# Combine weights spread over SBUF by DMA instead of by TensorE, and a third PSUM pair for the up products

## The chip, the core and the metric

The kernel runs on one core of one Trainium2 chip. The metric is the device time of one execution in microseconds (us); the runs' median is compared. The engines are TensorE (PE in the profile; its weight loads are PEld), VectorE (DVE), ScalarE (ACT), GpSimd (POOL) and SyncE (SP), which here only issues DMAs.

## What is computed

A gated cross-attention block, then a gated mixture of experts. x is 4 batches of 256 tokens of width 128; each batch attends to 1601 context rows.

```python
x = x + tanh(g_xattn) * xattn(layernorm(x), ctx)      # softmax over 1601 keys, one head of 128
h = layernorm(x)
# router: 16 experts in 4 groups; best 2 groups by the sum of their two best; best 4 experts in them
scores  = sigmoid(h @ w_gate.T)
combine = one_hot(idx) * w / (w.sum() + 1e-6)         # 1024 tokens x 16 experts, 4 non-zero a row
g = silu(einsum('th,efh->tef', h, w1_e)); u = einsum('th,efh->tef', h, w3_e)   # hidden width 64 each
routed = einsum('tef,ehf,te->th', g * u, w2_e, combine)
shared = swiglu(h, w1_s, w3_s, w2_s)                  # hidden width 128
x = x + tanh(g_ffn) * (routed + shared)
```

All experts are computed for all tokens; the combine weight scales the hidden values of an expert. Everything is float32. Most products are made as three fp32r matmuls of a high and a low part (`product`, L887 to L894).

## The kernel before

Tokens stand in 8 tiles of 128. The attention runs batch by batch, two query tiles each: scores into PSUM, a chunk maximum on VectorE, exponentials on ScalarE, 13 key tiles turned in seven pairs (copied out by ScalarE or VectorE) and multiplied with the context. The work of one batch is interleaved with the scores of the next; every engine's order is written out by hand, and semaphores tie the engines together. Each engine runs its list strictly in order.

The FFN works on transposed activations: features on partitions, 512 tokens (a half, two batches) as columns. It has 18 steps, 9 a half: step 0 and step 9 are the shared expert, the other 16 ("routed") take two experts each, expert 2k on partitions 0 to 63 and 2k+1 on 64 to 127. A step i is:

- TensorE, `up(i)`: three matmuls into h1, three into h3 (PSUM, two buffers each).
- ScalarE, `silu_of(i)` (L509): silu of h1 into SBUF.
- VectorE, `gate(i)` (L787 for shared, L790 for routed): silu times h3. For a shared step the result is z.
- VectorE, `combine(i)` (L800), routed steps only: gated times spread, where spread is the combine weight of each token, equal on the 64 partitions of an expert.
- ScalarE, `z_high(i)` (L515), and POOL, z_lo (L416), whose inputs z and z_hi lie in SBUF: the two parts of z, for all but the last two steps.
- TensorE, `down(i)`: three matmuls into the half's accumulator, issued three steps behind `up` (LAG = 3).

spread is made by TensorE: `spread_weights(i)` (L1041) multiplies `combT` (comb turned, 512 columns) with a selector `sel`, a 0/1 matrix of 1024 columns, into one of two PSUM banks (`ps_t`). The selector is made on POOL in `xn`'s place by a fill and two affine selects (L395 to L400), which stand ahead of `w_low(0)` (L381) in POOL's order, and is cast by VectorE (L850).

The combine weights themselves come from VectorE's router, parts 0 to 3 for each half (L711 to L760). Part 3 writes `comb`: high part in columns 0 to 15, low part in 16 to 31, the rest zero from a memset at the start. `turn_comb(h)` turns it into `ps_t` on TensorE (L1005), `move_comb(h)` copies it to `combT` on ScalarE (L519). For the second half router(1, 0) and (1, 1) follow combine(5), and router(1, 2) and (1, 3) follow gate(7), combine(7) and an early gate(8); turn_comb(1) follows up(10) and waits for combine(8).

Batch 3 is late: `residual(3)` (L670), `norm_y(3)` (L683), `turn_y(3)` and `yT_low(3)` run between the first steps of the FFN. `attention_scale` (L660 to L663) is a chain of tiny VectorE instructions; w_high (L632) casts an FFN weight to its high part and `w_low` subtracts it on POOL. `rsqrt` (L366) on POOL makes the reciprocal deviations.

SP's queue carries all loads, the last of them w2T, issued when w_low(0) is done, and then the four output stores.

Of the kernel before, what the change touches and what calls it, by code (L numbers as in the profile page):

```python
# [29 lines left out]
P = 128  # L30
D = 128
BATCHES = 4
# [33 lines left out]
SPLIT_RING = 4  # L66
LAG = 3

TURN_Y3 = 4
LOGITS3 = TURN_Y3 + 1  # L70
WARM = (8, 2, 1)
# [8 lines left out]
def build(nc, x, ctxT, ctxN, ctxTail, wq, wk, wvT, wgT, w1T, w3T, w2T, g_xattn, g_ffn, outT):  # L80
    with ExitStack() as stack:
# [56 lines left out]
        combT = sb("combT", [P, TOKENS], F32R)  # L138
        sel = sb("sel", [P, EXPERTS * HIDDEN], F32R)
# [24 lines left out]
        sel_raw = xn[:, :, :].rearrange("p a b -> p (a b)")  # L164
# [23 lines left out]
        s_sel = sem("s_sel")  # L188
# [45 lines left out]
        s_spread = sem("s_spread")  # L234
# [70 lines left out]

        def pieces(i):
# [8 lines left out]
        def _(sp):  # L315
# [31 lines left out]
            sp.dma_start(w_raw[:, 0, :], w2T).then_inc(l_w[2], 16)  # L347
            for n in range(PIECES * HALVES):
# [7 lines left out]
        def _(pool):  # L356
# [39 lines left out]
            pool.wait_ge(s_fill, 3)  # L396
            nc.gpsimd.affine_select(out=sel3, in_=sel3, compare_op=ALU.not_equal, fill=1.0, base=0,
                                    pattern=[[-1, EXPERTS], [0, HIDDEN]], channel_multiplier=1).then_inc(s_fill, 1)
            pool.wait_ge(s_fill, 4)
            nc.gpsimd.affine_select(out=sel3, in_=sel3, compare_op=ALU.not_equal, fill=1.0, base=-EXPERTS,  # L400
                                    pattern=[[-1, EXPERTS], [0, HIDDEN]], channel_multiplier=1).then_inc(s_fill, 1)
# [21 lines left out]
        def _(act):  # L423
# [59 lines left out]
            def exp_logits(h):  # L483
                act.wait_ge(s_logit_sb, QT * (h + 1))
                if h >= 1:
                    act.wait_ge(s_comb, h)
# [15 lines left out]
            def silu_of(i):  # L502
# [3 lines left out]
                if i >= 2:  # L506
                    act.wait_ge(s_z, i - 1)
                for m in pieces(i):
                    nc.scalar.activation(silu[i % 2][:, m], h1[i % 2][:, m], ACT.Silu).then_inc(s_silu, 1)  # L509
# [7 lines left out]
            def move_comb(h):  # L517
                act.wait_ge(s_combT, h + 1)
                nc.scalar.copy(combT[:, h * HTOK:(h + 1) * HTOK], ps_t[:, 0, :]).then_inc(s_combT_sb, 1)  # L519
# [44 lines left out]
            for i in range(2, STEPS):  # L564
                if i == TURN_Y3:
                    move_y(3)
                silu_of(i)
                if i == LOGITS3:

# [612 lines left out]
```

## Time and profile before

| | us |
|---|---|
| Median of the runs (124.25 to 124.98) | 124.84 |
| Profiled execution, span from first to last instruction | 123.1 |
| Attention, up to the turn of the first weights | 0 to 75 |
| FFN with the last of batch 3 and the second router | 75 to 100 |
| FFN, steps 11 to 17 | 100 to 118 |
| End: last down products, finish, store | 118 to 123 |

The profile describes one execution. Busy time is what an engine spends in instructions, waits within an instruction included: a VectorE instruction that is held by something shows as a long one, not as idle time. "Idle before" an instruction is the engine's wait ahead of it, with what ended it. TensorE's matmuls overlap, so their recorded length is greater than the distance between them. The granted clock of TensorE was 1.00 (2.4 GHz) in nearly every slice. POOL's spans are rough.

### The profile page before, as it was taken

The page shows a single profiled execution, that of the slowest core. Times are in us where ns is not written, and L with a number is a line of the kernel's source. Part 1 is how long each engine was busy: PE and PEld are TensorE (multiplying, and loading weights), DVE is VectorE, ACT ScalarE, POOL GpSimd, SP SyncE. Part 2 cuts the span into 40 slices and gives each one's busy share as a digit, 9 for nine tenths or more (in the row PEclk, how much of TensorE's full clock was granted, in tenths as well). Part 3 has the DMA queues.
Part 4 walks back from the last instruction along what each step waited for, and adds up shares of the span by engine and source line. Part 5 has one row for each costly group of instructions (what it writes and reads, how often), then busy time and mean ns, then how long its engine had stood idle before and what let it go on. Part 6 is the DMA issues. An engine that isn't in the chain of part 4 may idle for free.

```text
span 123.1 us, 1927 instructions
## 1 busy us (share of the span) xinstructions
PE 112.3 (91%) x584; PEld 94.7 (77%) x584; DVE 92.9 (75%) x259; ACT 65.7 (53%) x144; POOL 50.2 (41%) x45
## 2 busy tenths in 40 slices
PE   5989989979969999999999998969998969999990
PEld 5879968949959889798988887848875748888860
DVE  2678878808998639896799994898999958766442
ACT  4255997476359182747583335328954265644500
POOL 2241903199934806230250230182453547566400
PEclk9999999999999999999999999999999999999999
DMA  3997699950033000000000000000000000020002
GB/s 105 334 367 235 258 413 426 409 204 7 0 66 134 0 0 0 0 0 0 5 0 0 0 3 0 0 0 0 5 0 0 0 0 3 0 88 3 5 0 85
DMA packets 4067, 9.71 MB, mean 79 GB/s; under 512 B 852, under 2 KB 2520, under 8 KB 4056
## 3 DMA queue, kind: packets, MB, share of 16 engines
q1 hardware_dynamic: 3768, 9.45, 20.7%
q10 hardware_dynamic: 288, 0.13, 0.4%
q8 instruction: 5, 0.08, 0.2%
q14 instruction: 6, 0.05, 0.1%
HBM read 9.06 MB, written 0.52 MB: 78 GB/s over the span
## 4 chain that ended last, share of the span: by engine, by line
PE 37%; DVE 33%; DMA 11%; issue 7%; ACT 7%; POOL 2%; DVEq 1%; ACTq 0%
DMA cT<-in_ctxT 9%; PE ps_x L962 6%; PE ps_s L892 5%; PE ps_s L894 5%; PE ps_s L893 5%; DVE attn_scale L663 4%; DVE chunk_max L637 3%; PE ps_x L946 3%; DVE y L683 3%; DVE stats L599 2%; PE ps_x L1041 2%; DMA x_sb<-in_x 2%; PE ps_x L1062 2%; POOL rstd L366 2%; PE ps_x L1064 2%
## 5 line engine op out<-in xcount | busy, mean ns | idle before, releaser
L962 PE MATMUL ps_x<-pT,cN 128*128 128x256 f32 (+1 forms) x104 | 26.9, 381 | 0.2
L416 POOL TENSOR_TENSOR z_lo<-probs,z_hi 128x512 fp32r<-128x512 f32 x11 | 14.2, 1293 | 13.9 <-ACT z_hi L515 13.9
L962 PEld LDWEIGHTS ps_x<-pT,cN 128*128 128x128 f32 (+1 forms) x104 | 17.7, 190 | 2.0 <-issue 0.7
L452 ACT ACTIVATE probs<-ps_s,neg_max 128x800 f32<-128x800 f32 (+2 forms) x21 | 14.6, 705 | 4.1 <-DVE neg_max L643 3.9
L946 PE MATMUL ps_x<-ident,probs 128*128 128x128 f32 (+1 forms) x104 | 16.0, 274 | 0.5 <-ACT probs L452 0.5
L637 DVE TENSOR_REDUCE chunk_max<-ps_s 128x1 f32<-128x800 f32 (+2 forms) x21 | 14.3, 708 | 2.6 <-PE ps_s L894 2.4
L790 DVE TENSOR_TENSOR probs<-probs,ps_s 128x512 f32<-128x512 f32 (+1 forms) x17 | 11.0, 654 | 6.6 <-PE ps_s L894 4.7
L366 POOL TENSOR_TENSOR rstd<-vareps,neghalf 128x2 f32<-128x2 f32 (+1 forms) x7 | 6.3, 900 | 23.3 <-DVE vareps L605 23.3
L464 ACT COPY pT<-ps_x 128x512 f32<-128x512 f32 x16 | 9.4, 586 | 11.2 <-PE ps_x L946 11.1
L509 ACT ACTIVATE probs<-ps_s 128x512 f32<-128x512 f32 (+1 forms) x19 | 10.9, 579 | 8.3 <-PE ps_s L894 8.1
L892 PE MATMUL ps_s<-yT_hi,w_hi 128*128 128x512 f32 x36 | 14.8, 412 | 0.5 <-DVE probs L790 0.5
L376 POOL TENSOR_TENSOR cT_lo<-cT,cT_hi 128x800 fp32r<-128x800 f32 (+2 forms) x9 | 10.5, 1191 | 11.2 <-ACT cT_hi L432 7.3
L946 PEld LDWEIGHTS ps_x<-ident,probs 128*128 128x128 f32 (+1 forms) x104 | 12.7, 140 | 3.0 <-ACT probs L452 0.8
L894 PE MATMUL ps_s<-yT_hi,w_lo 128*128 128x512 f32 x36 | 14.2, 393 | 0.0
L893 PE MATMUL ps_s<-yT_lo,w_hi 128*128 128x512 f32 x36 | 14.0, 390 | 0.0
L892 PE MATMUL ps_s<-cT_hi,q_hi 128*128 128x400 f32 (+1 forms) x28 | 11.5, 410 | 1.0 <-ACT probs L452 0.9
L381 POOL TENSOR_TENSOR w_lo<-w_raw,w_hi 128x1152 fp32r<-128x1152 f32 x3 | 7.9, 2641 | 10.7 <-DVE w_hi L632 10.7
L894 PE MATMUL ps_s<-cT_hi,q_lo 128*128 128x400 f32 (+1 forms) x28 | 9.7, 346 | 0.0
L893 PE MATMUL ps_s<-cT_lo,q_hi 128*128 128x400 f32 (+1 forms) x28 | 9.6, 345 | 0.0
L432 ACT CAST cT_hi<-cT 128x800 fp32r<-128x800 f32 (+2 forms) x12 | 7.0, 641 | 4.6 <-DMA cT<-in_ctxT 4.6
L515 ACT CAST z_hi<-probs 128x512 fp32r<-128x512 f32 x11 | 6.8, 620 | 4.2 <-DVE probs L800 4.2
L416 POOL TENSOR_TENSOR z_lo<-cT,z_hi 128x512 fp32r<-128x512 f32 x5 | 6.6, 1319 | 6.0 <-ACT z_hi L515 6.0
(128 smaller groups left out, 228.3 us busy)
## 6 DMA issues: line engine op xcount, KB each, us to landing
cN<-in_ctxN SPq DMA_DIRECT2D x4, 768.0 KB
cT<-in_ctxT SPq DMA_DIRECT2D x3, 800.5 KB, 11.0
w_raw<-in_w1T SPq DMA_DIRECT2D x1, 576.0 KB, 11.1
w_raw<-in_w3T SPq DMA_DIRECT2D x1, 576.0 KB, 12.0
w_raw<-in_w2T SPq DMA_DIRECT2D x1, 576.0 KB, 3.6
out_T<-xnT SPq DMA_DIRECT2D x4, 128.0 KB, 1.8
cT<-in_ctxT SPq DMA_DIRECT2D x1, 400.0 KB, 3.9
x_sb<-in_x SPq DMA_DIRECT2D x2, 128.0 KB, 3.0
```

What stands on the lines that cost most here:

```text
L376: nc.gpsimd.tensor_tensor(cT_lo[:, b % 2, a:e], cT[:, b % 2, a:e], cT_hi[:, b % 2, a:e].bitcast(F32), ALU.subtract).then_inc(s_cTlo, 1)
L416: nc.gpsimd.tensor_tensor(z_lo[:, k, :], z[i % Z_RING], z_hi[:, k, :].bitcast(F32), ALU.subtract).then_inc(s_zlo, 1)
L452: nc.scalar.activation(probs[:, b % 2, qt, a:e].rearrange("p (k w) -> p k w", k=banks), chunk_scores(s, c), ACT.Exp, bias=neg_max[:, s:s + 1],
L464: nc.scalar.copy(pT[0:r, g % PT_RING, 0:w], ps_t[0:r, g % 2, 0:w]).then_inc(s_pT["act"], 1)
L509: nc.scalar.activation(silu[i % 2][:, m], h1[i % 2][:, m], ACT.Silu).then_inc(s_silu, 1)
L637: nc.vector.tensor_reduce(chunk_max[:, s, c:c + 1], chunk_scores(s, c), AX.XY, ALU.max).then_inc(s_cmax, 1)
L790: nc.vector.tensor_tensor(gated[i % 2][:, m], silu[i % 2][:, m], h3[i % 2][:, m], ALU.mult).then_inc(s_gated, 1)
L892: nc.tensor.matmul(out, lh, rh, start=True, stop=False)
L893: nc.tensor.matmul(out, lh, rl, start=False, stop=False)
L894: return nc.tensor.matmul(out, ll, rh, start=False, stop=True)
L946: ins = nc.tensor.transpose(ps_t[0:rows(t), g % 2, o:o + P], probs[:, b % 2, qt, t * P:t * P + rows(t)], ident[:, :])
L962: ins = nc.tensor.matmul(ps_o[:, 0:SEQ], cN[0:r, b, t * D:(t + 1) * D], pT[0:r, g % PT_RING, n * SEQ:(n + 1) * SEQ], start=(t == 0), stop= ...
```

## The change

- The spread matmuls, `sel` and its three POOL instructions, its cast, and the memset of comb go.
- Router part 3 writes comb as eight copies of sixteen columns, two VectorE instructions: column e*64 + j*8 + k holds the weight of expert 2k+e, for j from 0 to 7. Turned, the rows k, k+8, k+16, ... of `combT` are the sixteen rows of routed step k. There is no high and low part any more.
- SP issues a DMA for each routed step, 16 in all, eight when a half's `combT` is written: sixteen rows of 512 columns, each to 8 partitions, 256 KB from SBUF to SBUF. The targets are buffers whose contents are no longer needed (context of batches 0 to 2, the parts of the transposed context).
- `combine` multiplies gated with that buffer, so both its inputs lie in SBUF. It takes over from `gate` the wait for a free z buffer.
- comb is turned through `ps_m`, and the freed `ps_t` becomes a third buffer for h1 and for h3: up(i) waits for step i-3, not i-2.
- VectorE's order: gate(1), gate(2), residual(3), combine(1), norm_y(3), combine(2), then gate and combine of each step in turn; router(1, 2) and (1, 3) follow combine(6); gate(8) is not taken ahead. turn_comb(1) follows up(9). silu(i) waits for gate(i-2), not for z.

```diff
+H_RING = 3
+TURN_COMB1 = LOGITS3 + 4
...
-        h1 = [ps_s[:, 0, :], ps_s[:, 1, :]]
-        h3 = [ps_s[:, 2, :], ps_s[:, 3, :]]
-        spread = [ps_t[:, 0, :], ps_t[:, 1, :]]
+        h1 = [ps_s[:, 0, :], ps_s[:, 1, :], ps_t[:, 0, :]]
+        h3 = [ps_s[:, 2, :], ps_s[:, 3, :], ps_t[:, 1, :]]
...
+            def weights(h):
+                sp.wait_ge(s_combT_sb, h + 1)
+                if h == 0:
+                    sp.wait_ge(s_pv, PAIRS * (BATCHES - 1))
+                else:
+                    sp.wait_ge(s_score, NCH * TILES)
+                for k in range(ROUTED):
+                    to = weight[h * ROUTED + k]
+                    rows = combT[k:P:ROUTED, h * HTOK:(h + 1) * HTOK]
+                    sp.dma_start(to, rows.unsqueeze(1).broadcast_to([2 * COPIES, HIDDEN // COPIES, HTOK])).then_inc(
+                        l_weight[h * ROUTED + k], 16)
...
-            sel3 = sel_raw.rearrange("p (e f) -> p e f", f=HIDDEN)
-            pool.wait_ge(s_xT, NGROUP)
-            nc.gpsimd.memset(sel_raw, 0.0).then_inc(s_fill, 1)
...
-                    nc.vector.tensor_tensor(comb[:, :, 0:EXPERTS].bitcast(F32R), r_w[:], bc(r_winv[:], EXPERTS),
-                                            ALU.mult)
-                    route(nc.vector.tensor_tensor(r_w[:], r_w[:], bc(r_winv[:], EXPERTS), ALU.mult))
-                    nc.vector.tensor_tensor(comb[:, :, EXPERTS:2 * EXPERTS], r_w[:], comb[:, :, 0:EXPERTS],
-                                            ALU.subtract).then_inc(s_comb, 1)
+                    copies = [P, HTILES, COPIES, ROUTED]
+                    for e in range(2):
+                        nc.vector.tensor_tensor(
+                            comb[:, :, e * P // 2:(e + 1) * P // 2].rearrange("p t (j k) -> p t j k", j=COPIES),
+                            r_w[:].rearrange("p t (k e) -> p t e k", e=2)[:, :, e, :].unsqueeze(2).broadcast_to(copies),
+                            r_winv[:].unsqueeze(2).unsqueeze(3).broadcast_to(copies),
+                            ALU.mult).then_inc(s_comb, 1)
...
+                if i >= Z_RING:
+                    done = min(i - Z_RING + 1, STEPS - END_STEPS)
+                    dve.wait_ge(s_zhi, done)
+                    dve.wait_ge(s_zlo, done)
+                w = routed_steps(i) - 1
+                dve.wait_ge(l_weight[w], 16)
                 for n, m in enumerate(pieces(i)):
                     dve.wait_ge(s_gated, routed_steps(i) + n)
-                    dve.wait_ge(s_spread, routed_steps(i))
-                    nc.vector.tensor_tensor(z[i % Z_RING][:, m], gated[i % 2][:, m], spread[i % 2][:, m],
+                    nc.vector.tensor_tensor(z[i % Z_RING][:, m], gated[i % 2][:, m], weight[w][:, m],
                                             ALU.mult).then_inc(s_z, 1)
...
-            for i in range(1, STEPS):
-                if i != FT - 1:
-                    gate(i)
+            gate(1)
+            gate(2)
+            residual(3)
+            combine(1)
+            norm_y(3)
+            combine(2)
+            for i in range(3, STEPS):
+                gate(i)
                 combine(i)
-                if i == TURN_Y3 - 3:
-                    residual(3)
-                if i == TURN_Y3 - 2:
-                    norm_y(3)
                 if i == TURN_Y3 - 1:
                     yT_low(3)
                 if i == LOGITS3:
                     router(1, 0)
                     router(1, 1)
-                if i == LOGITS3 + 2:
-                    gate(FT - 1)
+                if i == LOGITS3 + 1:
                     router(1, 2)
                     router(1, 3)
...
-                if i >= 2:
-                    pe.wait_ge(s_silu, i - 1)
-                product(h1[i % 2], (w_hi[:, 0, w_tile(i)], w_lo[:, 0, w_tile(i)],
+                if i >= H_RING:
+                    pe.wait_ge(s_silu, i - H_RING + 1)
+                product(h1[i % H_RING], (w_hi[:, 0, w_tile(i)], w_lo[:, 0, w_tile(i)],
...
-                if i == FT + 1:
+                if i == TURN_COMB1:
                     turn_comb(1)
-                elif i < STEPS - 1:
-                    spread_weights(i)
```

## Rows read from the trace of the kernel before

**Rows 1.** The page: the span, and busy time of each engine over it.

```profile
span 123.1 us, 1927 instructions
PE 112.3 (91%) x584; PEld 94.7 (77%) x584; DVE 92.9 (75%) x259; ACT 65.7 (53%) x144; POOL 50.2 (41%) x45
```

**Rows 2.** Busy us (instructions) by stretch: PE, PEld, DVE, ACT, POOL; then clock, DMA.

```profile
36.80:75.20 38.40, 37.89 (x230) 34.01 (x231) 31.75 (x99) 21.13 (x52) 12.34 (x9) 1.00 0.03 13
75.20:100.00 24.80, 21.94 (x104) 17.16 (x102) 21.86 (x62) 13.18 (x24) 9.81 (x8) 1.00 0.00 1
100.00:118.30 18.30, 18.30 (x81) 14.66 (x80) 11.69 (x21) 9.16 (x18) 10.40 (x8) 1.00 0.05 17
```

**Rows 3.** Timeline, start of batch 2: start us, us, engine, line, operation, [idle before].

```profile
27.83 0.95 POOL L395 MEMSET xn<- 128x1024 f32 x1
32.16 2.64 POOL L381 TENSOR_TENSOR w_lo<-w_raw,w_hi 128x1152 fp32r<-128x1152 f32 x1
...
29.14 0.75 DVE L632 CAST w_hi<-w_raw 128x1152 fp32r<-128x1152 f32 x1
32.24 2.58 DVE L663 TENSOR_SCALAR attn_scale<-inv_sum,tgates 128x2 f32<-128x2 f32 x1
...
35.66 0.93 ACT L452 ACTIVATE probs<-ps_s,neg_max 128x800 f32<-128x800 f32 x1 [1.49 <-DVE neg_max L643]
...
36.73 0.45 PE L892 MATMUL ps_s<-cT_hi,q_hi 128*128 128x400 f32 x1 [0.91 <-ACT probs L452]
```

**Rows 4.** The spread matmul's own line: duration ns, least, median, greatest.

```profile
L1041 PE MATMUL ps_x<-combT,sel x16: 393/397/499, 76.7 to 115.8; 128*128 128x512 f32 x16
```

**Rows 5.** Timeline of one steady step, and the gate's own line.

```profile
107.29 0.61 ACT L515 CAST z_hi<-probs 128x512 fp32r<-128x512 f32 x1
...
107.65 0.69 DVE L790 TENSOR_TENSOR probs<-probs,ps_s 128x512 f32<-128x512 f32 x1
107.98 1.30 POOL L416 TENSOR_TENSOR z_lo<-probs,z_hi 128x512 fp32r<-128x512 f32 x1 [1.01 <-ACT z_hi L515]
108.37 0.69 DVE L800 TENSOR_TENSOR probs<-probs,ps_x 128x512 f32<-128x512 f32 x1
...
L790 DVE TENSOR_TENSOR probs<-probs,ps_s x17: 415/687/690, 74.7 to 117.5; 128x512 f32<-128x512 f32 x15, 128x256 f32<-128x256 f32 x2
```

**Rows 6.** VectorE instructions beside a POOL one: timeline rows, and two lines' own durations.

```profile
80.65 0.90 DVE L683 TENSOR_SCALAR y<-x,meanvar,rstd 128x128 f32<-128x128 f32 x1
...
80.65 2.19 DVE L683 TENSOR_SCALAR y<-x,meanvar,rstd 128x128 f32<-128x128 f32 x2
...
81.47 1.29 POOL L416 TENSOR_TENSOR z_lo<-cT,z_hi 128x512 fp32r<-128x512 f32 x1
...
88.20 1.28 POOL L416 TENSOR_TENSOR z_lo<-probs,z_hi 128x512 fp32r<-128x512 f32 x1 [1.61 <-ACT z_hi L515]
91.21 1.10 DVE L734 SCALAR_TENSOR_TENSOR r_masked<-r_rank,r_sig 128x16 f32<-128x16 f32 x4
...
L714 DVE TENSOR_TENSOR r_pair<-r_sig x2: 193/632/1072, 64.9 to 88.5; 128x32 f32<-128x32 f32 x2
...
L745 DVE COPY r_top<-r_masked x2: 164/568/971, 71.5 to 96.2; 128x16 f32<-128x16 f32 x2
```

**Rows 7.** Timeline around the turn of the second half's weights.

```profile
98.67 0.22 DVE L760 TENSOR_TENSOR comb<-r_w,comb 128x64 f32<-128x64 f32 x1
...
99.64 0.63 PE L1005 MATMUL ps_x<-ident,comb 128*128 128x128 f32 x4 [1.11 <-DVE cT L800]
101.28 0.40 PE L892 MATMUL ps_s<-yT_hi,w_hi 128*128 128x512 f32 x1
```

**Rows 8.** DMA issues (KB each, median us to landing), and the first weights' copy.

```profile
w_raw<-in_w2T SPq DMA_DIRECT2D x1, 576.0 KB, 3.6
out_T<-xnT SPq DMA_DIRECT2D x4, 128.0 KB, 1.8
...
75.49 0.59 ACT L519 CAST combT<-ps_x 128x512 fp32r<-128x512 f32 x1 [0.59 <-PE ps_x L1005]
```

More of the change, by code:

```diff
@@ L163, in build @@
         out_sb = xnT
-        sel_raw = xn[:, :, :].rearrange("p a b -> p (a b)")
+        done_keys = cN[:, 0:BATCHES - 1, :].rearrange("p a b -> p (a b)")
+        done_scores = cT_lo[:, :, :].rearrange("p a b -> p (a b)").bitcast(F32)
+        done_hi = cT_hi[:, :, :].rearrange("p a b -> p (a b)").bitcast(F32)
+        ROUTED = FT - 1
+        COPIES = P // EXPERTS
+        weight = [done_keys[:, k * BANK:(k + 1) * BANK] for k in range(ROUTED)] \
+            + [done_scores[:, k * BANK:(k + 1) * BANK] for k in range(ROUTED // 2)] \
+            + [done_hi[:, k * BANK:(k + 1) * BANK] for k in range(ROUTED // 2)]
         ps_s = stack.enter_context(nc.psum_tensor("ps_s", [P, 4, BANK], F32))
@@ L233, in build @@
         s_h3 = sem("s_h3")
-        s_spread = sem("s_spread")
+        l_weight = [sem(f"l_weight{k}") for k in range(HALVES * ROUTED)]
         s_silu = sem("s_silu")
@@ L304, in routed_steps, with gate_done @@
             return i + 1 - (i // FT + 1)
+        def gate_done(eng, i):
+            if is_shared(i):
+                eng.wait_ge(s_z, i + 1)
+            else:
+                eng.wait_ge(s_gated, routed_steps(i))
         def pieces(i):
@@ L347, in _ @@
             sp.dma_start(w_raw[:, 0, :], w2T).then_inc(l_w[2], 16)
+            def weights(h):
+                sp.wait_ge(s_combT_sb, h + 1)
+                if h == 0:
+                    sp.wait_ge(s_pv, PAIRS * (BATCHES - 1))
+                else:
+                    sp.wait_ge(s_score, NCH * TILES)
[4 more added lines that the diff above has]
+                        l_weight[h * ROUTED + k], 16)
+            weights(0)
+            weights(1)
             for n in range(PIECES * HALVES):
@@ L518, in move_comb @@
                 act.wait_ge(s_combT, h + 1)
-                nc.scalar.copy(combT[:, h * HTOK:(h + 1) * HTOK], ps_t[:, 0, :]).then_inc(s_combT_sb, 1)
+                nc.scalar.copy(combT[:, h * HTOK:(h + 1) * HTOK], ps_m).then_inc(s_combT_sb, 1)
             for b in range(BATCHES):
@@ L567, in _ @@
                 silu_of(i)
+                if i == TURN_COMB1:
+                    move_comb(1)
                 if i == LOGITS3:
@@ L574, in _ @@
                     z_high(i - 1)
-                if i == FT:
-                    move_comb(1)
         @block.vector
@@ L695, in router_constants @@
             def router_constants():
-                nc.vector.memset(comb[:], 0.0)
                 link(nc.vector.memset(r_order[:], 0.0))
@@ L777, in gate @@
             def gate(i):
-                if i >= Z_RING:
+                if is_shared(i) and i >= Z_RING:
                     done = min(i - Z_RING + 1, STEPS - END_STEPS)
@@ L847, in _ @@
                                                 ALU.subtract).then_inc(s_wglo, 1)
-                    if b == 3 and qt == 0:
-                        dve.wait_ge(s_fill, 5)
-                        nc.vector.tensor_copy(sel[:, :], sel_raw).then_inc(s_sel, 1)
             first = PAIRS * (BATCHES - 1)
@@ L998, in turn_comb @@
             def turn_comb(h):
-                pe.wait_ge(s_comb, h + 1)
-                if h == 0:
-                    pair_moved(pe, PAIRS * BATCHES - 2)
-                else:
-                    pe.wait_ge(s_z, FT)
+                pe.wait_ge(s_comb, 2 * (h + 1))
+                pe.wait_ge(s_logit_sb, BATCHES if h else BATCHES - 1)
                 for t in range(HTILES):
-                    ins = nc.tensor.transpose(ps_t[:, 0, t * P:(t + 1) * P], comb[:, t, :], ident[:, :])
+                    ins = nc.tensor.transpose(ps_m[:, t * P:(t + 1) * P], comb[:, t, :], ident[:, :])
                 ins.then_inc(s_combT, 1)
```

57 lines of the change are left out of this document (17 added, 40 removed).

## The prediction

> **What bounds the kernel now.** I read the page first. TensorE is busy for 91% of the span and VectorE for 75% [rows 1], but that is an average over stages, so the second view is the busy time by stretch [rows 2]. From 36.8 to 75.2 us TensorE has 0.5 us of idle time. From 75.2 to 100 it has 2.9, while VectorE is busy for 21.9 of 24.8: here VectorE sets the pace. From 100 to 118.3 TensorE is never idle and VectorE has a third of the time free. The third view is the timeline at three places: the beginning of batch 2, where POOL builds the selector [rows 3]; the VectorE instructions that lie beside a POOL one [rows 6]; and the turn of the second half's weights, around 99 us [rows 7]. Where clock times are given below for the changed kernel they are on the old kernel's time scale, before the early gain is taken off.
>
> **Part 1, the selector goes.** POOL is at the fill and the two selects from 27.83, and w_low(0) can only start at 32.16, for 2.64 us [rows 3]. VectorE's attention_scale(0), a two-column instruction, starts at 32.24 and takes 2.58: it ends when POOL's w_lo does. Behind it on VectorE stand a chunk maximum and the negated maximum, ScalarE waits 1.49 us for that with the exponentials, and TensorE waits 0.91 us for the exponentials at 36.73 [rows 3]. Without the selector w_low(0) waits only for w_high(0), which ends at 29.89, so it runs from 29.97 to 32.6, and attention_scale is through at about 32.7. VectorE gains 2.1 us. ScalarE gains its 1.49. TensorE has its own work until 35.8 and gains all of its wait: **-0.9**. The next stretch is TensorE's, nearly without a gap [rows 2], so this gain is carried to the FFN. The 0.69 us selector cast and the memset of comb lie beside TensorE work or ahead of the first data: 0 (at most 0.3 for the cast, if VectorE were the bound where it stands).
>
> **Part 2, sixteen spread matmuls go.** Each occupies TensorE for one matmul's pitch, 0.23 us: the stretch from 100 to 118.3 holds 81 matmuls, 18.3/81 = 0.226, four of them short. The profile's 0.397 is its pipelined length [rows 4]. A full step of nine matmuls instead of ten takes 2.08 us, not 2.31. Before step 11 TensorE mostly waits for VectorE, so what is saved there only turns into waiting. Steps 11 to 17 lie in the stretch that TensorE bounds: 7 x 0.23 = **-1.6**.
>
> **Part 3, combine reads SBUF twice.** This is the part that may cost. Up to now `combine` reads the weight from PSUM. In the steady stretch it runs from 108.37 to 109.06 wholly inside POOL's z_lo (107.98 to 109.28) and is not slowed [rows 5]. Now both inputs lie in SBUF. What such an instruction does beside POOL is in rows 6: r_pair takes 0.19 alone and 1.07 when a z_lo runs beside it (the z_lo ends 89.48, it ends 89.54); the copy at 96.2 takes 0.97 instead of 0.16; four r_masked take 1.10; and norm_y's two instructions take 2.19. Taken against the same instructions free of POOL (the two pairs estimated at 0.6 and 0.4) these four places cost 4 us between 75.2 and 100. So a combine that meets a z_lo ends about 0.6 after it (its 0.69 less the start-up hidden in the wait). A z_lo that meets a combine waits likewise. The same pair shows who comes next: the first norm_y instruction, held since 80.65 by one z_lo, ended at 81.55, just after the next z_lo is recorded to start (81.47); the second was held until 82.84, when that one had ended. POOL's next was ready and still let one VectorE instruction in. The two engines take turns. Turn about, a step costs the port 1.2 to 1.3 for z_lo and 0.6 to 0.69 for combine, 1.8 to 2.0 us, which is under TensorE's 2.08. In the steady stretch the waits are therefore hidden behind TensorE: VectorE's free third and the third pair carry them. [...]
>
> **Part 4, the middle, 75 to 101.** I follow VectorE: gate, combine 0.69 each, ScalarE's z_hi 0.61, then z_lo 0.08 later, 1.3 long [rows 5]. A combine that follows a gate at once comes 0.64 to 0.72 after the previous combine, and the z_lo 0.73 after it (estimates from these rows), so it just slips in ahead. Elsewhere it waits. norm_y(3) stands ahead of combine(2) now and loses one z_lo, not two: y is ready 0.7 earlier. Then combine(4) is held by a z_lo (until 87.3), the first router instructions by another (until 90.0), the router's second part by a third (until 92.4): router(1,1) ends 1.3 later than now, at 93.6. Step 6 follows, and router(1,2) and (1,3) come right behind it instead of behind gate(8), two gates and a combine (2.1 us) earlier; one more z_lo (1.3) holds them. The new comb, two instructions of 256 columns at some 0.42 (the half-width gates' 0.415 is the nearest [rows 5]; 0.22 to 0.23 each if they cost what the old 64-column ones do [rows 7]), is 0.1 longer. It is ready at 98.95, against 98.89 [rows 7]. TensorE waits for it in order, since turn_comb(1) stands ahead of down(6). Behind it TensorE has down(6), up(10) and down(7) before up(11), where it now has only down(7) and a spread. It gains that the turn no longer waits 1.1 for combine(8) [rows 7]. But gate(7), combine(7), gate(8) and combine(8) come after comb now, combine(8) at 101.65, z_lo(7) at 102.85, down(7) 103.1. So up(11) starts at 103.1, against 101.28: **+1.8**. This is the uncertain term. If every wait at the port found a gap it would be about 0 or slightly negative; two more z_lo waits would make it +4.
>
> **Part 5, the DMAs.** Eight a half, 256 KB each, all on SP's queue, behind w2T (issued at about 33 now) and ahead of the output stores, which come when step 8 has long been summed. No load is passed. move_comb(0) ends at 76.1 now [rows 8], near 76.3 then. 128 KB takes 1.8 us to land and 576 KB 3.6 [rows 8], so I take 2.3 for 256 KB (bounds 1.8 and 3.6). By the Trainium skill, "SBUF — State Buffer", section "The DMA setup-cost knee", it would be 2.6, about 2 fixed and the rest by bytes, an estimate; the sum is the same. combine(1), which stands behind residual(3) now, wants it at 79.2: 0, or +0.7 at the upper bound. Later weights have 2 us each; the second half's land near 102.5, before combine(10).
>
> **Part 6, the third pair and the new place of the turn.** Up products three steps ahead cost nothing on their own; h1[2] and h3[2] need the last two pair copies, which VectorE makes ahead of the weights. attend(3) now waits for move_comb(0), over before up(2) is. comb(0) is 0.1 to 0.2 later but two spreads fewer follow: 0.
>
> **Sum.** -0.9 + 1.8 - 1.6 = -0.7, and 0.1 of the cast: -0.8. The profiled span is 123.1; the median of the runs is 124.84, so 1.7 lies around the span (start and end, which the change leaves). 124.84 - 0.8 = **124.0**.
>
> **Rivals.**
> Faster: the collisions are lighter than I count. In part 4 each is a matter of some 0.1 us between a combine and a z_lo. With the middle at 0 the sum is -2.6, 122.3; with the turn's old wait of 1.1 gained too, 121.2. For it: TensorE's total falls by 3.7. Against it: VectorE has little slack there [rows 2].
> Slower: the port becomes the bound in the steady stretch too. It decides where z_lo keeps getting in just before combine: z_lo 1.3, combine 0.6, z_hi 0.65, 0.08 to the next z_lo make 2.63 a step. That is over 2.31 and +0.32 for each of seven steps, +2.2 instead of -1.6, in all 127.9. With every other step so, 2.3, it is 125.7. For it: now z_lo starts 0.33 after gate and 0.39 ahead of combine, the bad order [rows 5]. Against it: the turns at 81.5.
> Late weights: each combine waits for its DMA; +0.7 to +1.0, 124.9.
> That the change does not do what it says: the spreads go, but TensorE only waits longer, because VectorE sets 100 to 118 too; that is the milder end of the slower one.
>
> **How the numbers follow.** Forecast, 123.1 to 125.2: 0.42, of which 0.12 is under 123.6. Faster rival: 0.22. Slower: 0.23. Late weights: 0.07. Anything else, even: 0.06. One per cent, 1.25 us, is about what a measurement of this kernel can tell from no change. Faster by over 1%: 0.34; within: 0.40; slower: 0.26. Both signs hold much, so the range is 121.7 to 127.0; the likeliest case's own is 123.1 to 125.2.
>
> **What would show it.** attention_scale(0) near 0.4 us long and no 0.9 wait of TensorE at 36; combines between 0.69 and 1.9 long instead of a flat 0.69; z_lo of up to 2 us; a TensorE wait of 3 to 4 us ahead of the second weight turn; thereafter steps of 2.08. If combines are flat 0.69, part 3 is wrong and the time is near 122. If steps after 103 are longer than 2.2, the slower rival holds. If combine(1) waits for the DMA, part 5 fails.

## The result, and the profile after

The kernel after takes 120.7 us (median, 120.55 to 121.11), the kernel before 124.55 in the same series: a ratio of 0.9715, 95% interval [0.9671, 0.9759]. The forecast was 124.0 with a range of 121.7 to 127.0. The direction was right, the size was not: the gain is 3.5 to 3.9 us, not 0.8. Some executions of most kernels are over 1.5% slower than the fastest of the same kernel; the ratios leave these slow ones out, but the traces of a_gated_psum, a_first_alone and a_first_alone_rstd_first are of such executions.

First the page of the kernel after, against [rows 1], then its busy time by stretch, against [rows 2] (PE, PEld, DVE, ACT, POOL; then clock, DMA).

```profile
span 118.3 us, 1889 instructions
PE 107.7 (91%) x568; PEld 91.6 (77%) x568; DVE 90.0 (76%) x255; ACT 65.8 (56%) x144; POOL 49.9 (42%) x42
```

```profile
34.80:73.00 38.20, 37.59 (x229) 33.73 (x227) 32.23 (x99) 20.88 (x52) 12.01 (x9) 1.00 0.01 3
73.00:97.00 24.00, 20.99 (x99) 16.45 (x99) 20.79 (x61) 13.52 (x26) 11.11 (x8) 1.00 0.39 88
97.00:113.50 16.50, 15.92 (x68) 12.89 (x69) 12.78 (x20) 8.88 (x17) 13.11 (x9) 1.00 0.62 144
```

The shares have hardly moved: TensorE is still busy for 91%, with 4.6 us less work. What moved is read by taking the same instruction in both traces. The span is cut at six of them:

| From, to | before | after | difference | forecast |
|---|---|---|---|---|
| start, to VectorE's first q_lo (ahead of all that is changed but a memset) | 27.61 | 26.89 | -0.72 | 0 |
| to the first scores of batch 2 (36.73, 34.85) | 9.12 | 7.96 | -1.16 | -0.9 |
| to residual(3) (77.79, 75.73) | 41.06 | 40.88 | -0.18 | 0 |
| to up(11) (101.28, 97.92) | 23.49 | 22.19 | -1.30 | +1.8 |
| to the first matmul of the last full-precision down (117.44, 112.54) | 16.16 | 14.62 | -1.54 | -1.6 |
| to the end | 5.66 | 5.76 | +0.10 | 0 |

The first line is a difference in when the inputs arrive between two executions; it isn't the change's. One line is far off, and the forecast had its sign wrong: the middle, part 4.

The start of batch 2, timeline rows that answer to [rows 3]:

```profile
28.43 0.75 DVE L652 CAST w_hi<-w_raw 128x1152 fp32r<-128x1152 f32 x1
29.25 2.65 POOL L410 TENSOR_TENSOR w_lo<-w_raw,w_hi 128x1152 fp32r<-128x1152 f32 x1 [2.17 <-DVE w_hi L652]
31.53 0.40 DVE L683 TENSOR_SCALAR attn_scale<-inv_sum,tgates 128x2 f32<-128x2 f32 x1
...
34.85 0.43 PE L914 MATMUL ps_s<-cT_hi,q_hi 128*128 128x400 f32 x1
```

w_lo starts when w_hi is done, attention_scale(0) is 0.40 long instead of 2.58, and TensorE's 0.91 wait is gone.

The middle, timeline rows of VectorE and POOL. On L825, combine(1) to (4) come in this order; L703 is norm_y(3), L395 is rstd(3).

```profile
75.73 0.60 DVE L690 SCALAR_TENSOR_TENSOR x<-ps_x,attn_scale,x_sb 128x128 f32<-128x128 f32 x2
...
77.17 0.17 DVE L625 TENSOR_SCALAR vareps<-meanvar 128x2 f32<-128x2 f32 x1
77.55 0.69 DVE L825 TENSOR_TENSOR probs<-probs,cN 128x512 f32<-128x512 f32 x1 [0.21 <-DMA cN<-combT]
78.16 0.60 DVE L703 TENSOR_SCALAR y<-x,meanvar,rstd 128x128 f32<-128x128 f32 x2
78.86 0.69 DVE L825 TENSOR_TENSOR cT<-probs,cN 128x512 f32<-128x512 f32 x1
...
80.32 0.92 DVE L825 TENSOR_TENSOR probs<-probs,cN 128x512 f32<-128x512 f32 x1
...
82.31 0.69 DVE L825 TENSOR_TENSOR probs<-probs,cN 128x512 f32<-128x512 f32 x1
...
77.42 0.70 POOL L395 TENSOR_TENSOR rstd<-vareps,neghalf 128x2 f32<-128x2 f32 x1 [5.31 <-DVE vareps L625]
78.97 1.72 POOL L436 TENSOR_TENSOR z_lo<-probs,z_hi 128x512 fp32r<-128x512 f32 x1 [0.86 <-ACT z_hi L535]
80.66 1.75 POOL L436 TENSOR_TENSOR z_lo<-cT,z_hi 128x512 fp32r<-128x512 f32 x1
82.37 1.76 POOL L436 TENSOR_TENSOR z_lo<-probs,z_hi 128x512 fp32r<-128x512 f32 x1
...
95.70 1.83 POOL L436 TENSOR_TENSOR z_lo<-probs,z_hi 128x512 fp32r<-128x512 f32 x1 [3.03 <-ACT z_hi L535]
```

Three things are to be seen. norm_y(3) takes 0.60, where it took 2.19 [rows 6]: no z_lo stands beside it. Combines start just ahead of a z_lo, and the z_lo is the longer one (1.72 to 1.76, against 1.30 in [rows 5]): the access to SBUF that VectorE and POOL share, called the port here, is shared as forecast, but mostly POOL pays, and mostly its result isn't needed for another step. And combine(1) waited 0.21 for its DMA; that wait turns out to be what the case hangs on.

TensorE at the second turn, against [rows 7], and two starts of down steps:

```profile
93.60 0.66 PE L1026 MATMUL ps_x<-ident,comb 128*128 128x128 f32 x4 [1.97 <-DVE comb L777]
...
97.58 0.50 PE L1069 MATMUL ps_x<-z_lo,w_hi 128*128 128x512 f32 x1 [0.77 <-POOL z_lo L436]
97.92 0.39 PE L914 MATMUL ps_x<-yT_hi,w_hi 128*128 128x512 f32 x1
...
105.58 0.40 PE L1066 MATMUL ps_x<-z_hi,w_hi 128*128 128x512 f32 x1
107.66 0.40 PE L1066 MATMUL ps_x<-z_hi,w_hi 128*128 128x512 f32 x1
```

Behind the turn a step is 2.08, as forecast. One lengthened z_lo is on the path: that of step 7, 1.83 from 95.70, beside combine(8). TensorE waits 0.77 for it, and up(11) comes behind. At its length alone of 1.30 it would have ended 0.5 earlier (an estimate). And the weights' DMAs, issues and landing, against [rows 8]:

```profile
cN<-combT SPq DMA_DIRECT2D x8, 256.0 KB, 4.9
cT_lo<-combT SPq DMA_DIRECT2D x4, 256.0 KB, 4.2
cT_hi<-combT SPq DMA_DIRECT2D x4, 256.0 KB, 5.0
```

### The profile page after: what moved, and what is told of

It reads as the page before. It is cut to its first block, busy times and chain, and to the rows that moved or that the text cites. A ratio compares the mean times of both kernels' runs of the same rounds, so it can differ in the third digit from the quotient of the medians.

```text
span 118.3 us, 1889 instructions
## 1 busy us (share of the span) xinstructions
PE 107.7 (91%) x568; PEld 91.6 (77%) x568; DVE 90.0 (76%) x255; ACT 65.8 (56%) x144; POOL 49.9 (42%) x42
## 4 chain that ended last, share of the span: by engine, by line
PE 51%; DVE 16%; POOL 10%; issue 9%; DMA 6%; ACT 5%; SPq 1%; DVEq 0%; POOLq 0%
PE ps_x L984 11%; POOL z_lo L436 9%; PE ps_x L968 7%; PE ps_s L914 6%; PE ps_s L916 5%; PE ps_s L915 5%; DMA x_sb<-in_x 3%; ACT probs L472 3%; DMA cN<-combT 3%; DVE attn_scale L683 2%; PE ps_x L1069 2%; PE ps_x L916 2%; PE ps_x L915 2%; DVE chunk_max L657 2%; PE ps_x L914 2%
## 5 line engine op out<-in xcount | busy, mean ns | idle before, releaser
L436 POOL TENSOR_TENSOR z_lo<-probs,z_hi 128x512 fp32r<-128x512 f32 x11 | 17.1, 1559 | 13.4 <-ACT z_hi L535 13.4
L395 POOL TENSOR_TENSOR rstd<-vareps,neghalf 128x2 f32<-128x2 f32 (+1 forms) x7 | 5.9, 847 | 23.6 <-DVE vareps L625 23.5
L914 PE MATMUL ps_s<-yT_hi,w_hi 128*128 128x512 f32 x24 | 9.9, 415 | 0.0
L916 PE MATMUL ps_s<-yT_hi,w_lo 128*128 128x512 f32 x24 | 9.5, 395 | 0.0
L915 PE MATMUL ps_s<-yT_lo,w_hi 128*128 128x512 f32 x24 | 9.4, 393 | 0.0
L674 DVE COPY pT<-ps_x 128x512 f32<-128x512 f32 (+1 forms) x12 | 7.0, 597 | 2.4 <-PE ps_x L968 2.3
L436 POOL TENSOR_TENSOR z_lo<-cT,z_hi 128x512 fp32r<-128x512 f32 x5 | 7.9, 1588 | 1.1 <-ACT z_hi L535 1.1
L529 ACT ACTIVATE probs<-ps_s 128x512 f32<-128x512 f32 x12 | 7.2, 598 | 1.8 <-PE ps_s L916 1.8
```

Of the source, the lines that this page charges most:

```text
L436: nc.gpsimd.tensor_tensor(z_lo[:, k, :], z[i % Z_RING], z_hi[:, k, :].bitcast(F32), ALU.subtract).then_inc(s_zlo, 1)
L529: nc.scalar.activation(silu[i % 2][:, m], h1[i % H_RING][:, m], ACT.Silu).then_inc(s_silu, 1)
L914: nc.tensor.matmul(out, lh, rh, start=True, stop=False)
L915: nc.tensor.matmul(out, lh, rl, start=False, stop=False)
L916: return nc.tensor.matmul(out, ll, rh, start=False, stop=True)
```

## The experiments

All ratios are to the kernel before, with their 95% interval.

### The selector, both ways

`b_sel_late` is the kernel before with w_low(0) ahead of the selector's three instructions; `a_pool_fill` is the kernel after with the fill and both selects put back where they were, their result unread.

```diff
 b_sel_late                              a_pool_fill
+            w_low(0)                    +  nc.gpsimd.memset(sel_raw, 0.0)
             sel3 = sel_raw...           +  nc.gpsimd.affine_select(out=sel3, ...)
...                                      +  nc.gpsimd.affine_select(out=sel3, ...)
-            w_low(0)                       w_low(0)
```

> The kernel before, with one move: on POOL w_low(0) stands ahead of the selector's fill and two selects instead of behind them. Nothing else is changed. Theory 1 (the early gain is the 2.6 us hold of attention_scale(0) by w_lo): attention_scale(0) falls from 2.6 to about 0.4 us, TensorE's wait of 0.9 at batch 2 goes, and the kernel is 0.9 to 1.2 us faster than before (ratio 0.990 to 0.993). Rival (the gain at this place in the changed kernel was only an input load that landed earlier in that execution): no difference to the kernel before beyond 0.3 us.

> The changed kernel, with the fill and the two selects put back on POOL ahead of w_low(0), into a buffer that nobody reads (and no cast). Theory 1: attention_scale(0) is 2.5 us long again and the kernel loses 0.9 to 1.2 us of its gain, so about 121.8 against 120.7, ratio to before about 0.980. Rival (VectorE or the port has slack that takes it up later): ratio stays at 0.972.

b_sel_late: 0.9939 [0.9903, 0.9974], 0.8 us faster. a_pool_fill: 0.9815 [0.9744, 0.9885], 1.2 slower than after, though the two intervals overlap a little. Its timeline has the whole old chain again:

```profile
31.52 2.64 POOL L410 TENSOR_TENSOR w_lo<-w_raw,w_hi 128x1152 fp32r<-128x1152 f32 x1
31.61 2.57 DVE L693 TENSOR_SCALAR attn_scale<-inv_sum,tgates 128x2 f32<-128x2 f32 x1
...
36.09 0.45 PE L924 MATMUL ps_s<-cT_hi,q_hi 128*128 128x400 f32 x1 [0.90 <-ACT probs L482]
```

Part 1 holds: 0.8 to 1.2 us, and the shortened attention_scale(0) and the lost wait are in the traces.

### The third pair and the port

`a_two_pairs` is after with two PSUM pairs; `a_gated_psum` uses the bank pair so freed for gated, so that combine has one SBUF input again.

```diff
-H_RING = 3
+H_RING = 2
-        h1 = [ps_s[:, 0, :], ps_s[:, 1, :], ps_t[:, 0, :]]
+        h1 = [ps_s[:, 0, :], ps_s[:, 1, :]]
...
+        gated = [ps_t[:, 0, :], ps_t[:, 1, :]]      # a_gated_psum only
```

> The changed kernel with two PSUM buffers for h1 and h3 instead of three, so up(i) waits for step i-2 again. Theory A (the third pair lets TensorE run ahead while VectorE does the router, so it is a real part of the middle's gain): 1 to 2 us slower than the changed kernel, ratio to before 0.98 to 0.99, with TensorE waits for gate in the middle. Theory B (the middle gained from order and from the port being cheap, pairs do not matter): within 0.4 us of the changed kernel, ratio 0.970 to 0.975.

> The same kernel with two pairs, and gated kept in the two PSUM banks that are free then, so combine has one input in PSUM and one in SBUF. To be held against a_two_pairs. It takes the collision of combine with z_lo away and nothing else. Theory of my prediction (VectorE loses several z_lo waits in the middle): 1.5 to 3 us faster than a_two_pairs. New theory (POOL pays, not VectorE, and z_lo is not needed for another step): z_lo goes back from 1.6 to 1.3 us, combine is a flat 0.69, yet the time is within 0.6 us of a_two_pairs.

0.9728 [0.9645, 0.9811] and 0.9752 [0.966, 0.9843]. With gated in PSUM every combine has a mean of 0.69 and z_lo is short again (its own line: least, median, greatest):

```profile
L436 POOL TENSOR_TENSOR z_lo<-probs,z_hi x11: 1266/1296/1300, 71.0 to 112.2; 128x512 fp32r<-128x512 f32 x11
```

In after the same line has 1263/1720/1852. So the collisions are real, and what they cost beside a_two_pairs is too small for these intervals, which are about 1 us to either side; the 0.5 of step 7's z_lo fits into them. Part 3's mechanism was right, and most of its price went to the engine with slack. Of the third pair nothing shows in the medians. In the trace of a_two_pairs TensorE stands 1.95 us for gate(7) in the middle of up(9), in place of the 1.97 ahead of the turn.

### Where the order stands

Each takes back or shifts one piece of the new order: `a_norm_old` VectorE's old one (combine(1) ahead of residual(3)), `a_router_late` the old place of router(1, 2) and (1, 3) and of the turn, `a_turn_down_move_early` puts the turn behind down(6) and move_comb(1) a step earlier. `b_norm_early` gives the new place of norm_y to the kernel before; `b_norm_early_sel_late` adds the late selector.

```diff
 a_norm_old                                a_router_late
             gate(1)                       -                if i == LOGITS3 + 1:
-            gate(2)                       +                if i == LOGITS3 + 2:
-            residual(3)                   +                    gate(FT - 1)
             combine(1)                                         router(1, 2)
-            norm_y(3)                                          router(1, 3)
+            residual(3)
+            gate(2)                        a_turn_down_move_early
             combine(2)                                     down(i - LAG)
+            norm_y(3)                     +                if i == TURN_COMB1: turn_comb(1)
```

> The changed kernel with VectorE's old order in one place: gate(1), combine(1), residual(3), gate(2), combine(2), norm_y(3). Theory O (much of the unforeseen gain of the middle is that norm_y(3) now runs before any z_lo has started, so turn_y(3) comes 2.3 us earlier against the first weights' turn): combine(1) stands waiting for the first weights' DMA, norm_y meets z_lo, turn_y(3) comes 2 to 4 us later than in the changed kernel and the kernel is 1.5 to 3 us slower, ratio 0.985 to 0.995. Rival (the loss is made up before the second router): under 0.5 us slower, ratio under 0.976.

> The changed kernel with the second half of the second router at its old place, behind gate(7), combine(7) and an early gate(8), and turn_comb(1) behind up(10). Theory P (router(1,2) two steps earlier is what brings comb forward): comb is ready 2.1 us later, but TensorE has up(10) to fill the wait; weights land later and combine(10) waits for them 2 us more; 0.5 to 1.5 us slower, ratio 0.976 to 0.984. Rival (the place of the router does not matter, as TensorE's later stretch is bound by itself): within 0.4 us.

> The changed kernel with two moves: on TensorE turn_comb(1) stands behind down(6), not ahead of it, and on ScalarE move_comb(1) stands a step earlier, behind silu(8). TensorE's wait of 1.97 us for comb is then partly filled by down(6) (0.7 us), and the weights' DMAs start 1.7 us earlier, so combine(10) waits 0 instead of 1.5. Theory Q (TensorE's waits are what is left): 0.7 us faster than the changed kernel, ratio 0.966. Rival (POOL's queue of late z_lo bounds from step 7 on, so the wait only moves to down(7)): no change, ratio 0.972.

> The kernel before, selector and spreads and all, with VectorE's new order in one place: gate(1), gate(2), residual(3), combine(1), norm_y(3), combine(2). It tests whether the order alone gives the gain that I missed in the middle. Theory O (norm_y now runs before a z_lo has begun: 0.6 us instead of 2.2, and ahead of combine(2), so turn_y(3) 1.5 to 2 us earlier): 1 to 2 us faster than before, ratio 0.984 to 0.992. Rival (the second router's VectorE work bounds the middle, so an earlier turn_y only makes TensorE wait later): under 0.4 us, ratio 0.997 or more.

> The same with w_low(0) ahead of the selector on POOL as well: both cheap reorderings in the kernel before, no DMA. If the two add up (they lie in different stages): 0.8 to 1.2 us faster than b_norm_early, ratio 0.976 to 0.985. If the second is swallowed: as b_norm_early.

a_norm_old: 1.0154 [1.0096, 1.0211]. Timeline of VectorE:

```profile
77.82 0.69 DVE L825 TENSOR_TENSOR probs<-probs,cN 128x512 f32<-128x512 f32 x1 [3.96 <-DMA cN<-combT]
78.43 0.60 DVE L690 SCALAR_TENSOR_TENSOR x<-ps_x,attn_scale,x_sb 128x128 f32<-128x128 f32 x2
...
81.35 2.51 DVE L703 TENSOR_SCALAR y<-x,meanvar,rstd 128x128 f32<-128x128 f32 x2
```

With combine(1) in its old place VectorE stands 3.96 us for the first weight, and residual(3) behind it: the DMAs make this kernel slower than before unless the new order covers them. The new order gives the kernel before nothing that can be told (b_norm_early 0.9968 [0.9932, 1.0004]; b_norm_early_sel_late 0.9902 [0.9866, 0.9938], against 0.9939 for the late selector alone). norm_y(3) takes 0.60 in b_norm_early as well, yet from residual(3) to the second comb it needs 20.34 us, and before 20.49: a short norm_y(3) by itself isn't the gain. a_router_late: 0.9794 [0.9751, 0.9838], 0.7 to 1.0 us slower than the two series of after (0.9715 and, below, 0.9741), with intervals that still overlap; combine(10) waits 2.98 for its weight, where it waits 1.50 in after. a_turn_down_move_early: 0.9681 [0.9639, 0.9723], which can't be told from after.

### Sixteen matmuls put back

`a_two_pairs_extra16` is a_two_pairs with a 512-column matmul in the place of each spread, its product unread.

```diff
+            def extra(i):
+                nc.tensor.matmul(ps_t[:, i % 2, :], w_hi[:, 0, w_tile(i)], yT_hi[:, 0:HTOK],
+                                 start=True, stop=True)
...
+                if i < STEPS and not is_shared(i):
+                    extra(i)
```

> a_two_pairs with sixteen 512-column matmuls put back where the spreads stood in the kernel before (their result, in the two free banks, is read by nobody; nothing else waits for them). To be held against a_two_pairs (ratio 0.973). If the matmuls' own time is what the change saves on TensorE, each costs 0.23 us where TensorE bounds: 1.6 us for steps 11 to 17 (my sum), up to 3.7 for all sixteen if TensorE bounded the middle too. Theory M (VectorE bounds the middle, only the last seven count): ratio 0.985. Theory N (all count): ratio 1.002.

1.0097 [1.0066, 1.0128]: 4.6 us over a_two_pairs, where the matmuls' whole time is 16 x 0.226 = 3.6. Something else had changed. The timeline (VectorE's combine(1) and norm_y(3), POOL's rstd(3)) shows what:

```profile
77.57 0.69 DVE L825 TENSOR_TENSOR probs<-probs,cN 128x512 f32<-128x512 f32 x1
77.73 1.09 POOL L395 TENSOR_TENSOR rstd<-vareps,neghalf 128x2 f32<-128x2 f32 x1 [5.60 <-DVE vareps L625]
78.86 1.57 DVE L703 TENSOR_SCALAR y<-x,meanvar,rstd 128x128 f32<-128x128 f32 x2 [0.59 <-POOL rstd L395]
79.00 1.35 POOL L436 TENSOR_TENSOR z_lo<-probs,z_hi 128x512 fp32r<-128x512 f32 x1 [0.17 <-ACT z_hi L535]
```

combine(1) had not waited for its DMA. It started 0.16 ahead of rstd(3) and held it; norm_y(3) then came late enough to meet z_lo(1). In after rstd(3) started 0.13 ahead, and neither happened. The margin is small: in after the first weight is there 5.33 us after the first comb instruction (72.22 to 77.55), and VectorE is through vareps after some 5.12. Two extra matmuls ahead of residual(3) took up the 0.21: it starts 3.79 after comb, where it was 3.51. A new theory, R: **which of rstd(3) and combine(1) comes first decides the middle, and it is the landing of the first weight that decides which.** Its rival: the order is a symptom, and what costs is traffic, or VectorE's work at other places.

### The race

`a_one_weight` issues one weight DMA a half, so that no weight is late; the other seven steps of the half take the weights of the first (other values are computed there, with the same instructions). `after_again` repeats after beside it.

```diff
-                for k in range(ROUTED):
+                for k in range(1):
...
+                w = w // ROUTED * ROUTED
                 dve.wait_ge(l_weight[w], 16)
```

> The changed kernel with one weight DMA a half instead of eight; all eight combines of a half read the first buffer. It leaves out the weights of the other seven steps. It prices what the DMAs cost beyond the first's landing: if their traffic or the 5 us landing of a queued one were on the path, up to 1 us faster than the changed kernel (combine(10) waits 1.5 us for its weights there); if the wait is absorbed, as TensorE bounds that stretch: within 0.4 us, ratio 0.969 to 0.975. The first DMA of a half should land after 3.1 us in either case if the landing time is its own and not the queue's.

> The changed kernel itself, once more, as the yardstick for this call: ratio 0.970 to 0.974 if nothing drifts. The input load of context 1, for which ScalarE waits near 22 us, may land 0.7 us earlier or later in the profiled execution, and the span with it.

a_one_weight: 0.995 [0.9914, 0.9985], after_again: 0.9741 [0.9687, 0.9796]. Taking seven eighths of the DMAs away costs 2.6 us. The one DMA that is left lands after 2.9 to 3.0 us instead of 3.1. Then the order alone: `a_extra16_rstd_first` adds one wait to the sixteen matmuls, `a_best` adds it to a_turn_down_move_early, and `a_first_alone` with `a_first_alone_rstd_first` make the first weight land early by holding the second DMA's issue until the first has landed.

```diff
 ..._rstd_first, a_best                     a_first_alone, a_first_alone_rstd_first
             residual(3)                    +  if h == 0 and k == 0:
+            dve.wait_ge(s_rstd2, BATCHES)  +      sp.wait_ge(l_weight[0], 16)
             combine(1)
```

> a_two_pairs_extra16 (two pairs, sixteen matmuls that nobody reads) with the same wait for rstd(3) before combine(1). Its profile showed that the two extra matmuls ahead of attend(3) had pushed it to the bad side of the race (rstd 1.09, norm_y 1.57), so its 1.0097 mixes two things. If the matmuls alone cost what a step that TensorE bounds pays, seven or eight by 0.23: ratio 0.985 to 0.99. If all sixteen count: 1.002. If the race played no part: 1.01 as before.

> The changed kernel, with SP holding back the second weight DMA of the first half until the first has landed. Nothing is left out and nothing else moved. Theory R (the race at rstd): without the others behind it the first DMA lands a few tenths earlier, as with one DMA only, combine(1) then starts ahead of POOL's rstd(3), whose SBUF reads are held (1.1 us instead of 0.70), y(3) is 1.2 us late and meets z_lo(1), combine(4) is held by a z_lo, the second router is late, TensorE waits long enough before it for the granted clock to fall, and the kernel is 2 to 3 us slower although its weights come sooner: ratio 0.990 to 0.997. Rival (the loss with one DMA had another cause, such as the other seven DMAs' absence): as the changed kernel, 0.970 to 0.976.

> The same, and VectorE waits for rstd(3) before combine(1), so the order at the port no longer hangs on when the weights land. Theory R: all of the loss is gone, 120.5 to 121.5, ratio 0.968 to 0.976, with rstd at 0.70, norm_y at 0.60 for its two and no fall of the clock. Rival: the loss stays.

> The changed kernel with three edits: turn_comb(1) behind down(6), move_comb(1) a step earlier, and the wait for rstd(3) before combine(1). The third should change nothing in the typical execution but take the risk of the race away. Expected 120.0 to 120.5, ratio 0.964 to 0.970; a gain over the changed kernel of 0.3 to 0.7 us, if any.

a_extra16_rstd_first: 0.9904 [0.9871, 0.9937], 2.4 us better than without the wait. Over a_two_pairs it takes 2.2 more, within about 1 us; that is the sixteen matmuls, and some 0.4 of the added wait is in it (below). But a_first_alone gives 1.0018 [0.9979, 1.0056], worse than R said, and with the wait 1.0011 [0.9973, 1.0048]: nothing comes back. Taken as a test of R that is a miss. The trace of the latter:

```profile
78.21 0.70 POOL L397 TENSOR_TENSOR rstd<-vareps,neghalf 128x2 f32<-128x2 f32 x1 [5.32 <-DVE vareps L627]
...
79.55 0.60 DVE L705 TENSOR_SCALAR y<-x,meanvar,rstd 128x128 f32<-128x128 f32 x2
81.26 0.93 DVE L827 TENSOR_TENSOR cT<-probs,cN 128x512 f32<-128x512 f32 x1 [1.11 <-DMA cN<-combT]
...
84.82 1.74 DVE L827 TENSOR_TENSOR probs<-probs,cN 128x512 f32<-128x512 f32 x1
...
87.90 1.30 DVE L731 TENSOR_SCALAR r_den<-expneg 128x64 f32<-128x64 f32 x1
```

rstd(3) and norm_y(3) are short again, but my edit made the second weight late: combine(2) waits 1.11, and from there combine(4), r_den and the router meet z_lo's of their own. The edit has a cost of its own, so it couldn't tell the theories apart. The pair that can has all weights early and differs in the wait alone:

> Repeats the kernel after with one weight DMA a half (seven of eight steps take the weights of the first; it computes another function there). Both theories expect what it gave before: 0.992 to 0.998 of the time before, combine(1) without a wait for its DMA, started ahead of rstd(3), rstd(3) 1.1 to 1.2 us, norm_y(3) 1.5 us, and two waits of TensorE behind 93 us with a granted clock near 0.5 after them.

> The kernel after with one weight DMA a half, as in the run beside it (seven of eight steps take the weights of the first), and VectorE waits for rstd(3) before it issues combine(1). No weight is late here, so nothing but the order of rstd(3) and combine(1) differs from the run beside it. Theory R (what the landing time decides is which of rstd(3) and combine(1) runs first; lost, it costs 2.4 to 3 us): rstd(3) 0.70, norm_y(3) 0.60, and 0.968 to 0.980 of the time before, near the kernel after. Its rival (the missing DMAs themselves, or the earlier combines, make that kernel slow): within 0.5% of the run beside it, 0.990 to 1.0.

0.9965 [0.993, 1.0] and 0.9737 [0.9691, 0.9782]: one wait, which makes VectorE do less at first, gives 2.8 us. R stands for this pair and for the sixteen matmuls. The kernels that bear on it (D is the time from residual(3) to the second comb, all but the ratio from the traces):

| | first of the two | rstd(3) | norm_y(3) | D | ratio |
|---|---|---|---|---|---|
| after, after_again | rstd, by 0.13 | 0.70 | 0.60 | 17.05, 17.04 | 0.9715, 0.9741 |
| a_one_weight, again | combine, by 0.08 | 1.17 | 1.55 | 19.74, 19.75 | 0.9950, 0.9965 |
| a_one_weight_rstd_first | rstd | 0.70 | 0.59 | 17.48 | 0.9737 |
| a_two_pairs_extra16 | combine, by 0.16 | 1.09 | 1.57 | 19.69 | 1.0097 |
| a_extra16_rstd_first | rstd | 0.70 | 0.60 | 17.52 | 0.9904 |
| a_first_alone | combine, by 0.09 | 1.16 | 1.55 | 20.83 | 1.0018 |
| a_first_alone_rstd_first | rstd | 0.70 | 0.60 | 20.37 | 1.0011 |

In a_pool_fill, a_two_pairs, a_turn_down_move_early and a_best rstd(3) is first too, and D is 17.08 to 17.49. a_router_late has rstd(3) first and 19.68, as its router comes two steps later.

The held rstd(3) and norm_y(3) are only 1.4 of the 2.7 us in D. The rest is what follows from the shift: in a_one_weight_again combine(4) is held (1.76, against 0.69 with the wait) and r_den (1.29 against 0.18), and r_pair longer (1.32 against 0.97). One lost turn at the port leads to others. a_best, which can't lose it, gives 0.9725 [0.9678, 0.9772]: no faster than after, as after wins the race anyway, by 0.13.

## Why the prediction was wrong

**Part 1 (-0.9) held**: -1.16 in the trace, 0.8 and 1.2 in the two runs. **Part 2 (-1.6) held**: -1.54 from up(11) on, with steps of 2.08; all sixteen are worth 1.8 to 2.2, within about 1 us. **Part 6 (0)** met nothing that the runs could tell from 0. "The slower rival", the port as the bound of the steady stretch, didn't come: steps stay at 2.08.

**Part 3** named the right mechanism, and the two engines do take turns. It said that a z_lo waits likewise, but its price was only what VectorE loses. By the rows above POOL pays 0.4 to 0.5 a meeting, mostly in a place with slack. What VectorE lost between residual(3) and comb comes to 2.3 us in after (combine(3) 0.23, combine(5) 0.27, r_pair 0.77, r_masked 0.66, r_w 0.36), against 4 before [rows 6]. The Trainium skill, "SBUF — State Buffer", section "Who interferes with whom", says that a VectorE instruction with two SBUF inputs contends with a GpSimd one that reads SBUF, and that one with at most one such input doesn't, outside the two-port modes. The traces agree with the first, and a_gated_psum with the second: its combines, with one SBUF input, take 0.69 and z_lo 1.30. The condition counts. The copy of [rows 6] has one input and took 0.97 instead of 0.16; norm_y, attention_scale(0) and r_den, each a tensor_scalar, were held too. The section names copy and tensor_scalar among the kinds that can run in those modes.

**The step that failed is part 4**, "+1.8, the uncertain term", the waits in the middle. Its course was: norm_y(3) loses one z_lo, combine(4) is held, the first router instructions, then the router's second part, and at last router(1, 2) and (1, 3) by one more z_lo. The first four are what a_one_weight_again does (norm_y(3) 1.55, combine(4) 1.76, r_den 1.29, r_pair 1.32); of the fifth, 1.3, only 0.36 came, at r_w. There residual(3) to up(11) takes 25.32, which is +1.83 on before's 23.49. That this meets +1.8 so closely is partly luck: most of the fifth hold is missing, and TensorE's clock, which had no term, had fallen there and took some 0.5 (an estimate, from the last section's rows). But in the main the chain was followed rightly, for a kernel in which combine(1) starts at once. In the kernel after it doesn't, and the term is -1.30, 3.1 less. TensorE's wait ahead of the second turn, forecast at 3 to 4, is 1.97.

**What set it off was part 5.** I took 2.3 us for the first landing; it took 3.1 (issued at 74.34, there at about 77.5; the median of the sixteen is 4.9, with their likes ahead of them in the queue). That is within the bounds I gave, 1.8 to 3.6, but I priced lateness as a cost only ("0, or +0.7 at the upper bound"). The 0.21 us that combine(1) waited let rstd(3) go first, and in the two pairs of runs that order was worth 2.4 and 2.8. The prediction doesn't name rstd(3) at all, the one instruction whose start was 0.13 us from the other outcome, and gave the case in which the waits find their gaps 0.22. By the Trainium skill, "SBUF — State Buffer", "The DMA setup-cost knee", the landing would be 2.6, an estimate; the first landing measured is 3.1, and the measurement decides. Part 5 missed in the second half too: combine(10) should have found its weight and waits 1.50, though from up(11) on the forecast's gain came all the same.

Part of the outcome stays unsplit. By the medians the early gain (0.8 to 1.2) and the sixteen matmuls (1.8 to 2.2) make up 2.6 to 3.4 of the 3.5, which leaves little for the rest of the middle; by the profiled executions the middle is -1.3. The runs' intervals are too wide to say which. That the middle isn't +1.8 is shown; how far below 0 it lies is not.

## What to carry to other kernels

Where a small instruction on the critical path shares a port with a large one that isn't, ask which starts first, by how many nanoseconds, and what the answer hangs on; price both answers. A semaphore wait that keeps the large one back until the small one is done cost 0.4 here and was worth up to 2.8. And an experiment that takes load away can lose such a race: read the order in its trace before its time is taken for the load's price.

## What the runs showed that I had not expected

TensorE's granted clock can fall behind waits of this size. In a_one_weight_again TensorE waited 1.30 us up to 93.93 and 2.74 up to 97.62; busy time by stretch, then the turn and the matmuls behind it:

```profile
96.00:98.00 2.00, 0.38 (x2) 0.38 (x3) 1.93 (x6) 0.00 (x0) 0.69 (x1) 0.86 0.00 0
98.00:100.00 2.00, 2.00 (x8) 1.71 (x7) 1.73 (x4) 0.98 (x2) 0.28 (x1) 0.50 0.00 0
...
97.62 1.12 PE L1027 MATMUL ps_x<-ident,comb 128*128 128x128 f32 x4 [2.74 <-DVE comb L777]
...
99.39 0.63 PE L1070 MATMUL ps_x<-z_lo,w_hi 128*128 128x512 f32 x1
99.82 0.63 PE L915 MATMUL ps_s<-yT_hi,w_hi 128*128 128x512 f32 x1
...
102.14 0.40 PE L1070 MATMUL ps_x<-z_lo,w_hi 128*128 128x512 f32 x1
```

0.50 is the lower of the two levels, 1.2 GHz: a matmul's pitch is 0.43 there, where it is 0.23 at 2.4 GHz. In after, with a wait of 1.97 ahead of the turn, the clock stays at 1.00; in a_one_weight_rstd_first, with the same 1.97, it is 0.71 from 94 to 96 and 0.50 from 96 to 98. So the one wait doesn't decide it, and what does was not tested. It also fell in a_two_pairs (0.58 and 0.56 from 94 to 98). Nor does the kernel alone decide: over four executions of after the mean granted clock of the span was 1.00 twice (spans of 118.3 and 118.7 us) and 0.98 twice (118.8 and 119.1).

What it takes was not separated, but it isn't nothing. In this trace the z_lo of step 7 runs from 99.72 to 101.56, and the down matmul that reads it starts at 102.14, with no wait for it: without the matmuls at half the clock ahead of it, it could have started some 0.5 earlier (an estimate). The profiled execution of a_two_pairs, with the fall, has a span of 120.2, and its three others, with mean clocks of 0.996 to 1.00, have 118.5 to 118.7. Against it stand the four of a_pool_fill, 119.8 twice at 0.985 and 0.986 and 120.4 and 120.5 at 1.00. In the two series with one weight a half and the first turn lost, all 24 executions have a mean of 0.986 or less; with rstd(3) first, three of six have 1.00. So a part of the 2.8 us may be the clock's, brought on by the longer waits; the traces put 2.3 of it in D, which is VectorE's.
